# Sixteen-head cross attention: the query weight passed transposed, and the bias-value products of four heads in four column groups

## The edit

The host hands wq in already transposed (`wqT`, 2048 x 256), and it is loaded in the layout of wo, four heads of 128 rows, after the other three weights of the group. G reads it from the ring buffer; the transposes on TensorE and the copy on VectorE are gone. The bias-value products are not made for each head but once for the four heads of a weight group: head j of the group has its own 32 columns of TensorE and its own 32 partitions of the result, so `vwb` grows from 16 to 128 rows (row 32·j + g holds head 4·g + j). The bias probabilities are laid out to match: `probsb` has 128 columns, zero but for the 16 used.

```diff
-        probsb = sb("probsb", [P, 2, 16])
+        probsb = sb("probsb", [P, 2, P])
-        probsbT = sb("probsbT", [16, 2, P])
+        probsbT = sb("probsbT", [P, 2, P])
+        HEAD_ROWS = [(1, GROUP), (32, GROUP)]
-        bvhot = sb("bvhot", [P, H2, H2])
-        vwb = sb("vwb", [16, D])
-        headbuf = sb("headbuf", [P, 1568])
-        HEAD = 784
+        bvhot = sb("bvhot", [P, H2, 32])
+        vwb = sb("vwb", [P, D])
+        HEAD = 528
+        headbuf = sb("headbuf", [P, 2 * HEAD])
...
             def head_products2(a, h):
-                wq, _, _, wo = weights2(a, h)
-                o = (h % GROUP) * P
+                wo = weights2(a, h)[1]
...
-                ps, filled = take_wide(("kvq", a, h), 4, among=(0,))
+                ps, filled = take_wide(("kvq", a, h), 3 if h % GROUP == 0 else 2, among=(0,))
...
-                            mm(ps[:, m * 256:(m + 1) * 256], w[:, m, kc, :], cparts[:, part, kc, :],
+                            last = mm(ps[:, m * 256:(m + 1) * 256], w[:, m, kc, :], cparts[:, part, kc, :],
                                start=kc == 0 and i == 0, stop=kc == NC - 1 and i == 2)
-                mm(ps[0:16, 768:1024], bvhot[:, h, :], wo[:, h % GROUP, :], start=True, stop=True)
-                for kc in range(NC):
-                    m = nc.tensor.transpose(ps[:, 512 + kc * P:512 + (kc + 1) * P], wq[:, kc, o:o + P], ident[:])
-                m.then_inc(filled, 1)
+                        if m == 1 and kc == NC - 1 and h % GROUP:
+                            last.then_inc(filled, 1)
+                if h % GROUP == 0:
+                    for j in range(GROUP):
+                        last = mm(ps[32 * j:32 * j + 32, 512:768], bvhot[:, h + j, :], wo[:, j, :], start=True, stop=True)
+                    last.then_inc(filled, 1)
...
-                        m = mm(ps[:, c * 512:c * 512 + NK2], hb[:, 513 + c * P:513 + (c + 1) * P], hb[:, 0:NK2],
+                        m = mm(ps[:, c * 512:c * 512 + NK2], wq[:, h % GROUP, c * P:(c + 1) * P], hb[:, 0:NK2],
                                start=True, stop=True)
...
-                            m = nc.tensor.transpose(ps[0:16, P:2 * P], probsb[:, (u0 + step) % 2, :], ident[:])
+                            m = nc.tensor.transpose(ps[:, P:2 * P], probsb[:, (u0 + step) % 2, :], ident[:])
...
-                for m, w in enumerate(("wq", "wk", "wv")):
+                for m, w in ((1, "wk"), (2, "wv")):
                     sp.dma_start(wbuf[:, m, :].rearrange("p (c n) -> p c n", c=NC),
...
-                sp.dma_start(wbuf[:, 3, :].rearrange("p (h n) -> p h n", h=GROUP),
-                             t[f"L2_xattn_wo{a + 1}"].rearrange("(h p) n -> p h n", p=P)[:, h0:h0 + GROUP, :]
-                             ).then_inc(ring_loaded[g % 2], 16)
+                for m, w in ((3, f"L2_xattn_wo{a + 1}"), (0, f"wqT{a + 1}")):
+                    sp.dma_start(wbuf[:, m, :].rearrange("p (h n) -> p h n", h=GROUP),
+                                 t[w].rearrange("(h p) n -> p h n", p=P)[:, h0:h0 + GROUP, :]
+                                 ).then_inc(ring_loaded[g % 2], 16)
...
-            def head2(a, h):
+            def bias_values(a, h):
                 key = ("kvq", a, h)
                 dve.wait_ge(*wide.full(key))
-                ps = wide_ps[:, wide.slot(key), :]
-                v.tensor_copy(heads[h % 4][:, 513:769], ps[:, 512:768]).then_inc(wide.drained[wide.slot(key)], 1)
-                v.tensor_tensor(vwb[:, :], ps[0:16, 768:1024], vwb[:, :], ALU.add
+                v.tensor_tensor(vwb[:, :], wide_ps[:, wide.slot(key), 512:768], vwb[:, :], ALU.add
                                 ).then_inc(wide.drained[wide.slot(key)], 1)
...
-                    if h + 1 < H2:
-                        dve.wait_ge(*wide.empty(("kvq", a, h)))
-                        head2(a, h + 1)
+                    if (h + 1) % GROUP == 0 and h + 1 < H2:
+                        bias_values(a, h + 1)
...
-                            v.tensor_copy(probsbT[:, (u0 + step - 1) % 2, :], ps[0:16, P:2 * P]
+                            v.tensor_copy(probsbT[:, (u0 + step - 1) % 2, :], ps[:, P:2 * P]
...
-                    g.tensor_tensor(probsb[:, u % 2, :], s3[:, :, T], rcp[:, u % 3, :], ALU.mult).then_inc(prob_ready, 1)
+                    g.tensor_tensor(diagonal(probsb, u % 2 * P, HEAD_ROWS),
+                                    s3[:, :, T].rearrange("p (g j) -> p g j", j=GROUP),
+                                    rcp[:, u % 3, :].rearrange("p (g j) -> p g j", j=GROUP), ALU.mult).then_inc(prob_ready, 1)
...
+    for i in "12":
+        inputs["wqT" + i] = np.asarray(inputs.pop("L2_xattn_wq" + i)).T
```

More of the change, by code:

```diff
@@ L690, in weights2 @@
                 wbuf = wring[g % 2]
-                return [wbuf[:, m, :].rearrange("p (c n) -> p c n", c=NC) for m in range(3)] + [
-                    wbuf[:, 3, :].rearrange("p (h n) -> p h n", h=GROUP)]
+                return [wbuf[:, m, :].rearrange("p (h n) -> p h n", h=GROUP) for m in (0, 3)]
             def head_products2(a, h):
                 g = 4 * a + h // GROUP
-                wq, _, _, wo = weights2(a, h)
-                o = (h % GROUP) * P
+                wo = weights2(a, h)[1]
                 if h % GROUP == 0:
@@ L723, in precompute2 @@
                         norm_turn(2 + a, (TURN_AT[a].index(h),), (2,))
-                    wo = weights2(a, h)[3]
+                    wq = weights2(a, h)[0]
                     hb = heads[h % 4]
@@ L744, in precompute2 @@
                                 m = mm(ps[po:po + T, b * D:(b + 1) * D], heads[g % 4][:, 257 + b * T:257 + (b + 1) * T],
-                                       weights2(a, g)[3][:, g % GROUP, :], start=True, stop=True)
+                                       weights2(a, g)[1][:, g % GROUP, :], start=True, stop=True)
                         m.then_inc(filled, 1)
@@ L1354, in spread_bias_values @@
             def spread_bias_values(a):
-                v.tensor_copy(diagonal(bvhot, 0, [(17, 16)], 256),
-                              colrange(f"L2_bias_v{a + 1}")).then_inc(hot_ready, 1)
+                v.tensor_copy(diagonal(bvhot, 0, [(4 * 32 + 1, GROUP), (32, GROUP)]),
+                              colrange(f"L2_bias_v{a + 1}").rearrange("p (g j) -> p g j", j=GROUP)).then_inc(hot_ready, 1)
+            link(v.memset(probsb[:].rearrange("p a n -> p (a n)"), 0.0))
             spread_bias_values(0)
@@ L1394, in precompute2 @@
                 link(v.memset(vwb[:], 0.0))
-                head2(a, 0)
+                bias_values(a, 0)
                 for h in range(H2):
@@ L1616 @@
     arrays, args = {}, {}
+    inputs = dict(inputs)
+    for i in "12":
+        inputs["wqT" + i] = np.asarray(inputs.pop("L2_xattn_wq" + i)).T
     for name, value in inputs.items():
```

## The computation

```python
B, D, H, K = 4, 256, 16, 128          # 4 x 256 query rows, 4 x 64 context rows
def _cross_attention(q_in, kv_in, wq, bq, wk, bk, wv, bv, wo, bo, bias_k, bias_v):
    qh = (q_in @ wq + bq).reshape(b, q_len, H, K)
    kh = (kv_in @ wk + bk).reshape(b, t, H, K)
    vh = (kv_in @ wv + bv).reshape(b, t, H, K)
    kh = jnp.concatenate([kh, jnp.broadcast_to(bias_k, (b, 1, H, K))], axis=1)
    vh = jnp.concatenate([vh, jnp.broadcast_to(bias_v, (b, 1, H, K))], axis=1)
    logits = jnp.einsum('bqhk,bthk->bhqt', qh, kh) / jnp.sqrt(K)
    weights = jax.nn.softmax(logits, axis=-1)
    ctx = jnp.einsum('bhqt,bthk->bqhk', weights, vh).reshape(b, q_len, H * K)
    return ctx @ wo + bo
...
x = x + _cross_attention(layer_norm(x), xf_1, wq1, ...)
x = x + _cross_attention(layer_norm(x), xf_2, wq2, ...)
```

## Baseline

| what | value |
|---|---|
| time, median of 3 | 888.38 us (888.24 to 889.83) |
| profiled execution | 887.71 us, span 886.0 us |
| PE busy | 796.1 us (90%), 4823 instructions |
| PE weight loads busy | 600.9 us (68%) |
| DVE busy | 549.2 us (62%), 1090 instructions |
| ACT busy | 408.1 us (46%) |
| POOL busy | 365.1 us (41%) |
| DMA | 30.87 MB, mean 35 GB/s |
| chain that ended last | PE 70%, DVE 14%, issue 6%, POOL 5% |

### Its profile

How to read it: one execution, slowest core, us unless ns; L and a number is a source line. 1 busy time by engine, 2 the same in 40 slices (tenths; PEclk the granted TensorE clock), 3 DMA queues, 4 the chain that set the end, 5 groups by cost and what they waited for, 6 DMA issues and landing times.

```text
span 886.0 us, 13090 instructions
## 1 busy us (share of the span) xinstructions
PE 796.1 (90%) x4823; PEld 600.9 (68%) x4823; DVE 549.2 (62%) x1090; ACT 408.1 (46%) x965; POOL 365.1 (41%) x384
## 2 busy tenths in 40 slices
PE   3899999999579978869999999999998989876898
PEld 3788887887459745447775677777566769544598
DVE  3665756666583289965745756444579466379644
ACT  1676675867332257744452222554223231266431
POOL 3465453546520358854312663000466512257300
PEclk8999999999979989999999999999999989997799
DMA  7300000000000500001432000223000000200001
GB/s 187 129 2 1 1 1 1 2 1 1 1 1 1 188 2 1 1 1 48 149 137 95 1 1 1 95 97 95 1 1 0 1 1 1 95 1 1 1 13 37
DMA packets 24003, 30.87 MB, mean 35 GB/s; under 512 B 3628, under 2 KB 16772, under 8 KB 23940
## 3 DMA queue, kind: packets, MB, share of 16 engines
q1 hardware_dynamic: 23400, 30.03, 10.4%
q10 hardware_dynamic: 540, 0.01, 0.0%
HBM read 28.98 MB, written 1.05 MB: 34 GB/s over the span
## 4 chain that ended last, share of the span: by engine, by line
PE 70%; DVE 14%; issue 6%; POOL 5%; ACT 3%; ACTq 1%; DMA 1%; POOLq 0%; DVEq 0%
PE wide_ps L439 8%; PE narrow_ps L458 7%; PE narrow_ps L610 7%; PE wide_ps L757 7%; PE wide_ps L486 6%; PE wide_ps L710 5%; PE narrow_ps L792 5%; PE wide_ps L744 3%; PE wide_ps L731 3%; DVE scoresb L1229 2%; DVE mx L1238 2%; PE wide_ps L712 2%; PE wide_ps L419 2%; DVE sums L1245 2%; POOL probs L1521 2%
## 5 line engine op out<-in xcount | busy, mean ns | idle before, releaser
L914 ACT ACTIVATE probsT<-wide_ps 128x640 f32<-128x640 f32 (+1 forms) x104 | 86.1, 828 | 139.0 <-PE wide_ps L486 138.2
L1513 POOL TENSOR_TENSOR scoresb<-scoresb,mx 128x768 f32<-128x768 f32 (+1 forms) x40 | 70.7, 1768 | 167.9 <-DVE mx L1236 129.3
L1533 POOL TENSOR_TENSOR probs<-scoresb,rcp 128x512 f32<-128x512 f32 (+1 forms) x128 | 91.4, 737 | 77.6 <-DVE rcp L1313 77.6
L486 PE MATMUL wide_ps<-ident,probs 128*128 128x128 f32 x640 | 91.8, 282 | 29.0 <-POOL probs L1521 23.6
L486 PEld LDWEIGHTS wide_ps<-ident,probs 128*128 128x128 f32 x640 | 74.4, 145 | 56.4 <-issue 54.7
L1499 POOL TENSOR_TENSOR rstd<-veps,mhalf 128x1 f32<-128x1 f32 x56 | 32.1, 573 | 149.3 <-DVE veps L1164 149.3
L610 PE MATMUL narrow_ps<-probsT,vpad 128*64 128x128 f32 x640 | 83.4, 278 | 1.4 <-ACT xq L914 1.4
L1521 POOL TENSOR_TENSOR probs<-scoresb,rcp 128x1024 f32<-128x1024 f32 x40 | 78.9, 1972 | 8.3 <-DVE rcp L1246 8.3
L610 PEld LDWEIGHTS narrow_ps<-probsT,vpad 128*64 128x64 f32 x640 | 68.2, 136 | 13.8 <-issue 11.1
L439 PE MATMUL wide_ps<-xq_r,wstream_r 128*128 128x512 f32 x192 | 65.3, 424 | 8.5 <-issue 6.8
L458 PEld LDWEIGHTS narrow_ps<-wstream_r,hidden 128*128 128x128 f32 x576 | 69.1, 188 | 1.2 <-DVE xB L1192 0.5
(11 more groups left out here) (170 smaller groups left out, 1643.0 us busy)
## 6 DMA issues: line engine op xcount, KB each, us to landing
wstream<-in_L_xattn_wq SPq DMA_DIRECT2D x8, 512.0 KB, 3.9
wstream<-in_L_xattn_wk SPq DMA_DIRECT2D x8, 512.0 KB, 4.9
wstream<-in_L_xattn_wv SPq DMA_DIRECT2D x8, 512.0 KB, 5.8
wstream<-in_L_xattn_wo SPq DMA_DIRECT2D x8, 512.0 KB, 7.6
wstream<-in_L_xattn_mlp_w SPq DMA_DIRECT2D x2, 1024.0 KB, 6.1
wstream<-in_L_xattn_w_fc SPq DMA_DIRECT2D x2, 1024.0 KB, 7.6
xq<-in_x SPq DMA_DIRECT2D x1, 1024.0 KB, 5.6
wstream<-in_L_xattn_fc_w SPq DMA_DIRECT2D x1, 1024.0 KB, 4.8
```

The source lines that it names most:

```text
L486: m = nc.tensor.transpose(ps[:, j * P:(j + 1) * P], probs[:, u % 2, j * P:(j + 1) * P], ident[:])
L914: nc.scalar.activation(dst, src, ACT.Identity, **kw).then_inc(ring.drained[ring.slot(key)], 1)
L1513: g.tensor_tensor(s3[:, first:], s3[:, first:], mx[:, u % 3, first:].unsqueeze(2).broadcast_to([P, 16 - first, n_scores]), ALU.subtract).t ...
L1533: g.tensor_tensor(probs[:, u % 2, o:o + 2 * n].rearrange("p (i k) -> p i k", i=2), s3[:, :, lo:hi], rcp[:, u % 3, 0:2].unsqueeze(2).broadc ...
```

## Timing with the edit

Run time went down by 3.0%.

The changed kernel takes 862.08 us (median of 4; 861.02 to 867.96) beside 889.11 us for the kernel before (median of 4): ratio 0.9697, 95% interval 0.9667 to 0.9726, faster by about 27 us. Its profiled execution took 862.19 us, with a span of 860.5 us.

The account below looks back on a forecast made before the run. TensorE's queue was taken to bound the two preparations: 29.1 us leave over 32 heads, 4 to 7.6 us come back, net 21.5 to 25 us, likeliest 24 us, giving 864.5 us, range 860.5 to 869.5.

Parts of the forecast that it names:

- TensorE alone sets the pace there: In the two preparations of cross attention the chain of waits runs through TensorE alone; each microsecond taken off shortens the end.
- ScalarE's evacuations of the product buffer: In the preparations, two evacuations of the single product buffer stay hidden behind 1.30 us of TensorE products, with less to spare.
- Eight products in four column groups: In the preparations, eight bias-value products at 0.06 to 0.12 us, 0.5 to 0.95 us a group, 4 to 7.6 us over eight.
- The attention stages stood at nothing in the sum: The attention stages after the preparations were only said to be ordered behind them on TensorE's queue; no gain was counted.
- A saved microsecond at each stage's first heads: Less drain work of VectorE, one copy and three of four additions per four heads, may save another microsecond there.
- Late weights as the strongest way to no gain: In the preparations, six reloaded weight groups each 4 us late would lose 24 us again, giving 888.5 us; slower had chance 0.02.
- smaller pieces and shorter heads: Reasons for late weights: the transposed weight arrives in smaller pieces, last of its group, while heads pass faster.

## Looking back

### Why the prediction was right

The forecast was 864.5 us (860.5 to 869.5); measured were 862.08 us. The main cause is TensorE's time in the two preparations, where its queue alone sets the end: per head 0.54 us of 16-column bias-value products and 0.37 us of weight transposes left the chain of waits, 29.1 us over 32 heads, and 0.57 us for each of eight weight groups came back. The profiled preparations fell from 79.2 to 68.8 us and from 78.7 to 67.6 us, 21.5 us of the span's 25.5 us.

**TensorE alone sets the pace there: right.** With VectorE's copy per head put back as dead work, on the changed kernel, the preparations grew by only 1.5 and 0.8 us, though 32 copies of 0.42 us came back, and 1.2 us of the 1.5 us came from a lower clock. TensorE waited for these copies at the first heads of each stage (2.4 in place of 2.1 us) and once more for 0.2 us. Nor did it wait for ScalarE's evacuations of the product buffer in the changed kernel, which were expected to stay hidden.

**Eight products in four column groups cost 0.5 to 0.95 us a weight group: right.** They take 0.57 us. With the four products in one and the same column group they take 1.84 us, and the whole kernel 871.23 us (0.9793 of the kernel before, against 0.9697). It is the overlap of the column groups that pays, not only doing the products once per weight group.

**The way back to full width was not in the sum: 0.19 us a weight group, 1.5 us in all.** Behind the narrow products G takes 1.06 in place of 0.87 us. Before the change the transposes stood behind the narrow product and bore this: 0.37 us there and 0.22 us behind full-width ones. With the transposed weight alone G took the 1.06 us at every head, and the transposes proved to be worth 0.18 us each head, not 0.37. So the entries of the chain do not tell what each half of the change is worth. By them the transposed weight would give 11.8 us and the column groups 12.7 us. The transposed weight alone gave 8.9 us with an interval of 5.7 to 12.2 us, and in its profiled preparations 4.6 us, 1.5 us having been lost to a lower clock; the column groups alone gave 17.4 us, 4.3 us of it in the attention stages.

The Trainium skill, TensorEngine Tiling (Array Packing), Tiling Modes, says that changing the tiling mode, unlike changing the tile, drains TensorE. These rows agree in that 0.15 to 0.2 us more stands on the transposes, on G or on the key and value products when they come first behind narrow products. Behind the 16-column transpose of the bias probabilities nothing is added: the 16 products after it take 3.46 us, as they do behind a 128-column one. That a drain is the reason is therefore not shown, and the exception stays open.

**The attention stages stood at nothing in the sum: wrong, they gave 2.3 and 2.0 us.** This is the largest miss. They were only said to follow on the same queue, while the diff changes a product in them. The product of the 16 bias probabilities with `vwb` contracted 16 rows before and 128 after; it fell from 0.62 to 0.43 us, and the score products behind it from 3.68 to 3.48 us. With only these tiles padded to 128 rows in the old kernel, the attentions took 70.7 and 73.4 us, just as after the change, in place of 73.0 and 75.4 us; the total of that run (888.15 us beside 890.66 us) could not be told from no change. The Trainium skill, TensorE: Matmul & The Clock Gate, Why this matters for your kernels, says that a single product of 32 rows takes the same time as one of 128. In this kernel a product of 16 rows among full ones cost more than one of 128, 0.62 against 0.43 us for its two instructions, and for these the measurement decides; no run here has one of 32 rows.

**A saved microsecond at each stage's first heads: wrong.** TensorE still waits there for VectorE's addition into `vwb`: 2.1 us in the first preparation before and after, and in the second 1.6 us before, 2.1 us after. The addition is still the last to let go of the buffer there: ahead of it VectorE waits 0.7 us for GpSimd and scales normed rows for 0.8 us, which the change leaves as they were. The longer wait in the second comes from the shorter first attention: with only the tiles padded to 128 rows it is 2.1 us as well.

**Late weights as the strongest way to no gain: seen once, and small.** At the reload of the fourth group ScalarE waited 1.8 us for the transposed weight, and TensorE, through the split of that group's weights, 0.6 us; 0.2 us more at the second group stand behind ScalarE's own work. A loss of 24 us was never near. Of the two reasons that were given, smaller pieces and shorter heads, the runs point to the heads: with the transposed weight alone (the new load, preparations of 77.6 and 75.7 us) ScalarE waited for no weights, and with the column groups alone (the old load, preparations of 71.5 and 72.0 us) it waited 1.2 us in two waits, and TensorE lost 0.6 us behind the longer one. These are single executions.

Worked out from the entries: 29.1 us out, 8 x (0.57 + 0.19) = 6.1 us back, 4.3 us from the attentions, 0.8 us in the two waits for split weights and 0.5 us of the longer first wait lost, makes 26.0 us; the four stages measure 25.8 us. The missed return to full width and the missed attention gain have opposite signs, which is why the likeliest time lay only 2.4 us off: the mechanism in the preparations was right, and this closeness is in part luck.

### What to carry to other kernels

Where TensorE's queue sets the end, a small product can cost more than its own entry in the chain: look at the entry behind it as well, and compare it with the same entry behind a full-width product. Collect narrow products, give each its own column group (eight instructions took 0.57 us in four groups and 1.84 us in one), and do not put a lone one between full ones. A contraction over few rows that stands alone among full products may be cheaper padded with zeros to 128 rows.

### What the runs showed of the hardware that was not expected

- A product of 16 rows padded with zeros to 128 got faster: 0.62 to 0.43 us for the two instructions, and the next product 0.20 us less, 4.3 us over the two attention stages.
- The return from narrow to full-width products costs 0.15 to 0.20 us, on transposes (0.22 to 0.37 us), on G (0.87 to 1.06 us) and on the key and value products behind VW (1.41 to 1.61 us). Behind a 16-column transpose it costs nothing (3.46 us for the 16 products after it, as behind one of 128 columns).
